# Linear attention with the heads of a pair in turn and a packed state, one product for values and gate, and constant products in the softmax attention

### What is the reference?

```python
# layer 0 attention
scores = jnp.einsum('bhid,bhjd->bhij', q, k) * norm
scores = jnp.where(causal, scores, -jnp.inf)
attn = jax.nn.softmax(scores, axis=-1)
out = jnp.einsum('bhij,bhjd->bhid', attn, v)
...
# layer 1 attention, per token, for each head
S = S + ki[..., :, None] * vi[..., None, :]
z = z + ki
num = jnp.einsum('bhd,bhde->bhe', qi, S)
den = jnp.maximum(jnp.sum(qi * z, axis=-1), 1e-06)
out = num / den[..., None]
...
gate = jax.nn.sigmoid(x @ Wg)
return out @ Wo * gate
```

### Which lines change?

The score products of a chunk alternate between the two heads of a pair, which lie on rows 0 to 63 and 64 to 127. The state product of two heads together (128 key columns by 130 value columns, of which half is used) becomes one product for each head, 64 key columns by 65 value columns, the odd head on columns 64 to 127 of the array. The weights of values (256 columns) and gate (192) lie in one tile and are applied in one product of 448 columns per tile of tokens. Constant products are added to the softmax projection's end and to the softmax attention (one before each of the 72 max units of steps 0 to 3, and 31 before turns and scores named in FILL), and those after routing go from 12 to 3, those ahead of the experts from 8 to 4.

```diff
--- before.py
+++ after.py
@@ -205,9 +205,9 @@
 
 
 
-    def __init__(self, nc, k, name, src):
-        n = src.shape[1]
-        self.nc, self.src = nc, src
+    def __init__(self, nc, k, name, *srcs):
+        n = sum(src.shape[1] for src in srcs)
+        self.nc, self.srcs = nc, srcs
         self.raw = k.sb(name, [P, 2, n])
         self.high = k.sb(name + "_high", [P, 2, n], F32R)
         self.low = k.sb(name + "_low", [P, 2, n], F32R)
@@ -215,11 +215,15 @@
         self.parts = k.sem(name + "_parts")
 
     def load(self, eng):
-        for rows, at, where in ((slice(0, P), 0, slice(0, P)), (slice(P, D), 1, slice(0, DB)), (slice(P, D), 1, slice(DB, P))):
-            eng.dma_start(self.raw[where, at, :], self.src[rows, :]).then_inc(self.landed, 16)
+        first = 0
+        for src in self.srcs:
+            cols = slice(first, first + src.shape[1])
+            first += src.shape[1]
+            for rows, at, where in ((slice(0, P), 0, slice(0, P)), (slice(P, D), 1, slice(0, DB)), (slice(P, D), 1, slice(DB, P))):
+                eng.dma_start(self.raw[where, at, cols], src[rows, :]).then_inc(self.landed, 16)
 
     def split(self, pool):
-        pool.wait_ge(self.landed, 48)
+        pool.wait_ge(self.landed, 48 * len(self.srcs))
         self.nc.gpsimd.tensor_copy(self.high[:, :, :], self.raw[:, :, :]).then_inc(self.parts, 1)
         pool.wait_ge(self.parts, 1)
         self.nc.gpsimd.tensor_tensor(self.low[:, :, :], self.raw[:, :, :], self.high[:, :, :].bitcast(F32),
@@ -454,6 +458,8 @@
 
 STEPS = [(0, c) for c in range(NQ)] + [(1, c) for c in range(NQ)] + [(2, c) for c in reversed(range(NQ))]
 BOTH = (0, 1)
+FILL = {("turn", 0): 2, ("turn", 1): 6, ("score", 0): 7, ("turn", 2): 2, ("score", 1): 4, ("score", 2): 3, ("score", 4): 7}
+FILL_MAX = range(4)
 PROBS = 4
 POOL_BANKS, HELD, B_PV = 7, 4, 7
 
@@ -671,6 +677,7 @@
                 if n:
                     stack(n - 1)
             stack(NU - 1)
+            k.keep_busy(6, B_QK)
 
         @block.vector
         def _(dve):
@@ -797,8 +804,10 @@
                 g, c = STEPS[s]
                 if what == "max":
                     qt, pairs, kc, width = arg
-                    for bank in banks:
-                        wait_for_bank(bank)
+                    wait_for_bank(banks[0])
+                    if s in FILL_MAX:
+                        k.keep_busy(1, banks[0])
+                    wait_for_bank(banks[1])
                     diagonal = kc == c
                     for at, pair in enumerate(pairs):
                         for i in range(2):
@@ -817,6 +826,7 @@
                 elif what == "turn":
 
                     wait_for_bank(banks[0])
+                    k.keep_busy(FILL.get((what, s), 0), banks[0])
                     te.wait_ge(m_chain, CHAIN * (s + 1))
                     nc.tensor.transpose(k.PS[0:SHIFT_ROWS * JT, banks[0], 0:P],
                                         mparts[:, s % 2].rearrange("p j r t -> p (j r t)").bitcast(F32), k.ident).then_inc(slot_made, 1)
@@ -825,10 +835,11 @@
                 elif what == "score":
                     slot, pairs = arg
                     tiles = key_slots(s)[slot]
-                    if slot == 0 and pairs[0] == 0:
-                        te.wait_ge(m_placed[s % 2], 16 * HG * (s // 2 + 1))
                     for bank in banks:
                         wait_for_bank(bank)
+                    if slot == 0 and pairs[0] == 0:
+                        k.keep_busy(FILL.get((what, s), 0), banks[0])
+                        te.wait_ge(m_placed[s % 2], 16 * HG * (s // 2 + 1))
                     diagonal = tiles[-1][0] >= TPQ * c
                     first = True
                     for x, pair in enumerate(pairs):
@@ -1298,7 +1309,7 @@
     v_ones = k.sem("v_ones")
     units = [(m, pair, c) for m in "kq" for pair in range(NPAIR) for c in range(NQ)]
     NU = len(units)
-    rest = [(what, t) for what in ("turn", "v", "gate") for t in range(NT)]
+    rest = [(what, t) for what in ("turn", "rows") for t in range(NT)]
     with nc.Block() as block:
         @block.sync
         def _(sp):
@@ -1331,9 +1342,8 @@
                         last = nc.tensor.transpose(k.PS[:, bank, pair * P:(pair + 1) * P],
                                                    lin["kT"][:, pair, t * P:(t + 1) * P], k.ident)
                 else:
-                    n, m = (DIM1, "v") if what == "v" else (D, "g")
-                    te.wait_ge(w[m].parts, 2)
-                    last = product_xw(nc, k.PS[:, bank, 0:n], w[m].high, w[m].low, slice(0, n),
+                    te.wait_ge(w["vg"].parts, 2)
+                    last = product_xw(nc, k.PS[:, bank, 0:DIM1 + D], w["vg"].high, w["vg"].low, slice(0, DIM1 + D),
                                       k.xT, k.xl, slice(t * P, (t + 1) * P))
                 last.then_inc(made, 1)
 
@@ -1359,10 +1369,9 @@
                 ps = k.PS[:, i % 8, :]
                 if what == "turn":
                     last = nc.scalar.activation(lin["k"][:, t, :], ps[:, 0:DIM1], ACT.Copy)
-                elif what == "v":
-                    last = nc.scalar.activation(lin["v"][:, t, :, 0:D1], ps[:, 0:DIM1].rearrange("p (h d) -> p h d", d=D1), ACT.Copy)
                 else:
-                    last = nc.scalar.activation(lin["gate"][:, t, :], ps[:, 0:D], ACT.Sigmoid)
+                    nc.scalar.activation(lin["v"][:, t, :, 0:D1], ps[:, 0:DIM1].rearrange("p (h d) -> p h d", d=D1), ACT.Copy)
+                    last = nc.scalar.activation(lin["gate"][:, t, :], ps[:, DIM1:DIM1 + D], ACT.Sigmoid)
                 last.then_inc(kept, 1)
 
 
@@ -1416,9 +1425,9 @@
                     if c >= 1:
 
                         te.wait_ge(masked, c)
-                    for odd in range(2):
-                        rows = slice(odd * D1, (odd + 1) * D1)
-                        for pair in range(NPAIR):
+                    for pair in range(NPAIR):
+                        for odd in range(2):
+                            rows = slice(odd * D1, (odd + 1) * D1)
                             last = mm(k.PS[:, B_A + odd, pair * P:(pair + 1) * P], lin["kT"][rows, pair, c * P:(c + 1) * P],
                                       lin["qT"][rows, pair, c * P:(c + 1) * P], start=True, stop=True)
                     last.then_inc(scored, 1)
@@ -1441,9 +1450,10 @@
                     if c >= 1:
                         te.wait_ge(copied, c)
                     for pair in range(NPAIR):
-                        last = mm(k.PS[:, B_S, pair * 2 * HW:(pair + 1) * 2 * HW], lin["k"][:, c, pair * P:(pair + 1) * P],
-                                  lin["v"][:, c, 2 * pair:2 * pair + 2, :].rearrange("p o d -> p (o d)"), start=c == 0 and pair == 0,
-                                  stop=pair == NPAIR - 1, skip_group_check=True)
+                        for odd in range(2):
+                            last = mm(k.PS[odd * D1:(odd + 1) * D1, B_S, pair * HW:(pair + 1) * HW],
+                                      lin["k"][:, c, pair * P + odd * D1:pair * P + (odd + 1) * D1], lin["v"][:, c, 2 * pair + odd, :],
+                                      start=c == 0 and pair == 0, stop=pair == NPAIR - 1, tile_position=(0, odd * D1), skip_group_check=True)
                     last.then_inc(stated, 1)
                 if 1 <= r < NT + 1:
                     c = r - 1
@@ -1528,7 +1538,7 @@
                     for odd in range(2):
                         rows = slice(odd * D1, (odd + 1) * D1)
                         last = nc.scalar.activation(states[rows, c % STATES, :, odd, :],
-                                                    k.PS[rows, B_S, 0:NPAIR * 2 * HW].rearrange("p (q o d) -> p q o d", q=NPAIR, o=2)[:, :, odd, :],
+                                                    k.PS[rows, B_S, 0:NPAIR * HW].rearrange("p (q d) -> p q d", q=NPAIR),
                                                     ACT.Copy)
                     last.then_inc(copied, 1)
                 if 2 <= r < NT + 2:
@@ -1600,7 +1610,7 @@
                     last = nc.tensor.matmul(count[:, :, i, 1, :], k.oneb[:, :], by_group[:, :, other, 0, :], start=False,
                                             stop=i + other == 2 * TPG - 2, skip_group_check=True)
             last.then_inc(made, 1)
-            k.keep_busy(12, 7)
+            k.keep_busy(3, 7)
 
         @block.scalar
         def _(act):
@@ -1919,7 +1929,7 @@
                               start=True, stop=True)
                 last.then_inc(turned, 1)
 
-            k.keep_busy(8, B_O + 2)
+            k.keep_busy(4, B_O + 2)
             te.wait_ge(moe["unit_made"], 1)
             for u in range(AHEAD):
                 unit(0, u)
@@ -2139,7 +2149,7 @@
                     with k.room():
                         softmax_out(nc, k, att, loads=[slots, mlp["loads"]])
             k.rows(1)
-            w = {m: Weights(nc, k, f"w1_{m}", a[f"L1_attn_W{m}"]) for m in "kqvg"}
```

(1 more changed line is left out.)

### What does the profiler show before the change?

How to read it: one execution, slowest core, us unless ns; L and a number is a source line. 1 busy time by engine, 2 the same in 40 slices (tenths; PEclk the granted TensorE clock), 3 DMA queues, 4 the chain that set the end, 5 groups by cost and what they waited for, 6 DMA issues and landing times. The chain is left out here.

```text
span 833.6 us, 14228 instructions
## 1 busy us (share of the span) xinstructions
PE 741.5 (89%) x5317; PEld 493.5 (59%) x5317; DVE 563.2 (68%) x1275; ACT 444.4 (53%) x940; POOL 115.4 (14%) x92
## 2 busy tenths in 40 slices
PE   5898788989999999999998789999887999999992
PEld 4474443343443434342484458899635799999992
DVE  5755898897999989880096674166766656666651
ACT  0465144546777777779834269522452545565540
POOL 0300000000000000000004010000150015554553
PEclk9999569797999999999999799999997989999997
DMA  6000000000000000000011000000040135555534
GB/s 178 1 1 1 8 2 1 0 3 2 2 2 2 2 1 3 2 2 2 3 31 38 1 10 1 2 2 2 2 142 1 39 73 98 100 120 109 100 35 99
DMA packets 29142, 25.44 MB, mean 31 GB/s; under 512 B 7336, under 2 KB 26798, under 8 KB 28974
## 3 DMA queue, kind: packets, MB, share of 16 engines
q1 hardware_dynamic: 19812, 18.19, 7.9%
q0 software_dynamic: 6912, 4.72, 5.3%
q10 hardware_dynamic: 2352, 1.63, 0.7%
HBM read 18.04 MB, written 7.86 MB: 31 GB/s over the span
## 5 line engine op out<-in xcount | busy, mean ns | idle before, releaser
L880 DVE TENSOR_REDUCE pmax<-PS 128x1 f32<-128x512 f32 (+3 forms) x432 | 252.3, 651 | 30.5 <-PE PS L806 19.3
L919 ACT ACTIVATE probs<-PS 128x512 f32<-128x512 f32 x408 | 212.2, 612 | 97.9 <-PE PS L840 66.2
L806 PE MATMUL PS<-ks,qs 48*128 48x512 f32 (+2 forms) x480 | 107.0, 477 | 11.9 <-DVE pmax L880 7.2
L866 PE MATMUL PS<-probs,v 128*32 128x512 f32 (+1 forms) x960 | 115.2, 562 | 1.5 <-ACT o L922 1.4
L840 PE MATMUL PS<-qs,ks 50*128 50x512 f32 (+1 forms) x480 | 96.6, 441 | 9.8 <-DMA qs<-mT 5.2
L806 PEld LDWEIGHTS PS<-ks,qs 48*128 48x128 f32 x480 | 48.3, 205 | 94.1 <-DVE pmax L880 51.7
L1872 POOL DMA_INDIRECT row_sums<-expert_out,slot_index x48 | 77.4, 1613 | 120.7 <-DVE expert_out L1963 90.6
L361 POOL TENSOR_SCALAR xn<-h,mv,rstd 128x192 f32<-128x192 f32 x8 | 9.6, 1198 | 500.9 <-DVE rstd L390 400.5
L840 PEld LDWEIGHTS PS<-qs,ks 50*128 50x128 f32 x480 | 47.9, 200 | 48.2 <-ACT probs L919 18.3
L1910 PE MATMUL PS<-wo_parts,hid_high 128*128 128x384 f32 x240 | 70.1, 362 | 5.8 <-issue 4.8
L1970 DVE SCALAR_TENSOR_TENSOR hid_low<-PS,hid_high 128x320 fp32r<-128x320 f32 x96 | 45.1, 487 | 25.5 <-ACT hid_high L2069 24.9
(11 more groups left out here) (283 smaller groups left out, 1254.5 us busy)
## 6 DMA issues: line engine op xcount, KB each, us to landing
wo<-in_L_ffn_wo SPq DMA_DIRECT2D x8, 576.0 KB, 4.5
wi<-in_L_ffn_wi SPq DMA_DIRECT2D x8, 384.0 KB, 3.6
wi<-in_L_ffn_wi SPq DMA_DIRECT2D x16, 192.0 KB, 4.3
xn<-in_pe ACTq DMA_DIRECT2D x4, 384.0 KB, 6.1
row_sums<-h SPq DMA_DIRECT2D x2, 768.0 KB, 9.6
out<-row_sums SPq DMA_DIRECT2D x2, 768.0 KB, 5.8
qs<-mT SPq DMA_DIRECT2D x48, 4.0 KB
row_sums<-expert_out,slot_index POOLq DMA_INDIRECT x48, 3.6
```

Source lines behind the costliest of these rows:

```text
L806: mm = nc.tensor.matmul(k.PS[:, banks[i], at * width:(at + 1) * width], qs[rows, 2 * g + pair, qt * P:(qt + 1) * P], ks[rows, 2 * g + pair ...
L866: mm = nc.tensor.matmul(k.PS[HROW * j:HROW * (j + 1), B_PV, start:start + cols], v[:, kt, row:row + HROW], probs[n % PROBS][:, j, at:at + ...
L880: nc.vector.tensor_reduce(row[:, heads, kc], k.PS[:, bank, 0:width * len(pairs)].rearrange("p (a n) -> p a n", n=width), AX.X, ALU.max).th ...
L919: nc.scalar.activation(dst, src, ACT.Exp, scale=SCALE).then_inc(exped, 1)
```

### How fast was the old version?

| what | us |
|---|---|
| median of 3 timed runs | 848.87 |
| lowest, highest | 836.18, 849.24 |
| the profiled execution: time, span | 835.8, 833.6 |
| busy PE, VectorE, ScalarE | 741.5, 563.2, 444.4 |
| all constant products (113), PE busy | 56.1 |
| the 8 constant products ahead of the experts, at 661.91, in the chain that ended last | 1.89 |

### What happened to the run time?

Slower: a run takes 0.85% more time than it did.

The kernel after takes 849.94 us (median of 20 runs, 839.45 to 859.95); the kernel before, run beside it, 842.59 us (median of 20, 836.12 to 849.24). The ratio is 1.0085, 95% interval 1.0058 to 1.0113: slower by 0.85%, 7 us. A ratio is taken from executions within 1.5% of the fastest of their kernel alone, so it need not be the ratio of the medians beside it. The profiled execution of after was a long one, 857.46 us: the clock fell to its lower level at 70 us, in projections whose code the two kernels share, and 10.3 us of its length had come before the softmax attention began. So each stretch of it is given with its clock.

The account below looks back on a forecast made before the run. TensorE was taken to bound the linear stages, VectorE most of the early softmax attention; 9 us outside and 5 inside it, 14 off the profiled 835.8, gave 822. Predicted 824 us, range 812 to 838.

Parts of the forecast that it names:

- must mostly fit into waits for banks: Softmax attention: 103 constant products of 0.2 us at full clock (22 us) must mostly fit into waits for banks.
- 5 us won in the end: Softmax attention: 5 us net gain from the higher clock with constant products, between 12 won and 6 lost.
- The other half of the idea: Softmax attention: a higher clock pays only in stretches where TensorE is full at low clock, about 4 us each.
- Alternating the scores of a pair: Linear attention: the two heads overlap more, at most about 0.2 us a round; ScalarE's copy leaves some 0.1.
- The state product by heads: Linear attention: the state takes 0.5 us a round; four half-width products should cost the same or 0.2 less.
- The linear attention: Alternating scores and the split state product together: 2 to 5 us less, likeliest 3.
- Values and gate in one product: Value and gate products: ten matmuls per tile at 1.14 us become five at about 0.99; 2 to 3 us less over 16 tiles.
- Constant products after routing and ahead of the experts: With three after routing about 3 us go, later matmuls may take one back; four fewer ahead of experts save 0.9.
- the 9 us forecast there: Gain summed outside the softmax attention: linear attention, values and gate, routing and the start of the experts.
- The strongest way to the other side: Softmax attention: clock stays low, constant products take 0.42 us each in VectorE's chain, stage loses 25 us, time about 860; slower 0.04.

### Why was the prediction wrong?

The forecast was 824 us, faster; the kernel after took 849.9 against 842.6 before, a ratio of 1.0085 (1.0058 to 1.0113).

**Main cause: the 72 constant products before the max units of the softmax attention, at 0.15 us each after what their clock gives back.** The attention goes through 12 steps; in steps 0 to 3 there are 72 max units, score products whose row maxima VectorE reads, and one constant product stands in front of each. Taking only these 72 out of the kernel after gave 839.1 us, 10.9 less, a ratio to before of 0.9993 (0.9951 to 1.0034). Adding all constant products of the softmax part to the kernel before, and nothing else, gave 846.9 us (1.0067, 1.0027 to 1.0107). Doubling the 72 gave 860.4 us, 10.4 more.

The traces place only a part of this. From the first max unit to the end of step 3 the kernel before took 96.3 us at a clock of 0.75, the kernels with the 72 products 99.9 at 1.00, and the profiled execution of the kernel after, in which the clock had fallen at 70 us, 107.7 at 0.90. The fastest executions also lie close together, 836.1 us before and 839.5 after. How the rest of the 7 us comes about, and whether the products have a hand in where the clock falls, stays open.

**The step that failed: "must mostly fit into waits for banks".** The prediction had VectorE bounding most of the early softmax attention, and took it that TensorE, which waits there for banks, has room for 22 us of constant products, with 5 us won in the end. It had priced the waits at the low clock and the products at the high one, without asking which engine is full once both are as planned. In steps 2 and 3 at full clock TensorE was busy 70.7 of 71.6 us and VectorE 62.4. With the products in, TensorE bounds the stretch; one more of them per unit, at the same clock, added 0.18 us of its 0.21.

Besides, each product stands behind the wait for its unit's first bank, so it cannot use that wait; whether one ahead of it would cost less was not tried. And there was less clock to win than forecast: it stood at 0.50 from 90 to 100 us, but at 0.75 over steps 0 to 3.

The other half of the idea came true: the mean clock of a run rose from 0.932 to 0.964 with these products alone. It just bought less than it cost: the stretch of steps 2 and 3 took 69.8 us at clocks of 0.77 and 0.83 without them and 71.6 us at 1.00 with them. No run has the stretch at full clock without them. VectorE alone is busy 62.4 us in it, so it could not be shorter than that: the clock is worth at most 7.4 us there (69.8 less 62.4) and the products cost at most 9.2 (71.6 less 62.4), both estimates.

Over a whole run the granted clock rose with the work put in, from a mean of 0.932 to 0.964. The Trainium skill, "TensorE: Matmul & The Clock Gate", section "Part 1: The HAM clock gate", states that the clock is throttled by default and that "activity releases the throttle"; these means agree. One stretch does not: in the profiled execution of the kernel after the clock stood at 0.50 from 70.1 to 117.9 us while TensorE was busy 46.4 of these 47.8 us, and there the measurement decides.

**Alternating the scores of a pair: 0.1 us a round forecast, nothing found.** The eight instructions fill 0.64 us after and filled 0.65 before. The prediction held that ScalarE's copy would limit the gain; in fact there was none to limit, as the two row halves overlapped already in the old order: products of the two halves start 0.01 us apart in both.

**The state product by heads: "the same or 0.2 less" forecast, 0.13 us a round more found.** The products themselves are shorter, 0.38 us for 0.50, but between the output product (full array) and the state product (half the columns) the weight load stands idle 0.23 us in every round. With the old state product put back and all else kept, the round went from 3.58 to 3.45 us and the 16 rounds from 59.3 to 57.6. The linear attention was forecast at 3 us less and takes 1.6 more. The Trainium skill, "TensorEngine Tiling (Array Packing)", section "Key Properties", states that changing the tiling mode drains TensorE, and the 0.23 us of idle time in the trace agree with it.

**Values and gate in one product: 2 to 3 us forecast, 2.0 found in the products (18.8 to 16.8 us) and 1.7 in their stage.** The mechanism held; the matmul of 448 columns takes 0.207 us, not 0.198.

**Constant products after routing and ahead of the experts: 3 to 4 us forecast, about nothing found.** VectorE's wait after routing fell by 2.6 us, as forecast. But the stretch from dispatch to the experts' first output tile grew by 3.1 to 3.3 us, at a granted clock of 0.68 for 0.81. With the old counts put back the kernel took 844.6 us, a ratio of 1.0043 (1.0001 to 1.0085), which overlaps the interval of the kernel after, and the clock ahead of the first tile stayed at 0.67 in its profile. So the low clock there is not owed to the cut alone, and whether the cut gains or loses stays open.

Outside the softmax attention everything cancels: with its constant products removed, the kernel with all the rest of the change stands at 1.0011 (0.9963 to 1.0058), and the trace of that kernel and the one of before, alike in their clock through the softmax attention, stand 0.2 us apart at the last output tile. Of the 9 us forecast there, 2.5 came from routing and 1.7 from values and gate; the state product (1.7) and the start of the experts (3.1) gave them back.

The strongest way to the other side that was named, products that run at the low clock for lack of effect and cost 25 us, came in part and in some executions only. Steps 0 and 1 took 26.5 us before at a clock of 0.61, 28.3 to 28.4 with the products at 1.00, and 36.1 with them in the profiled execution of the kernel after, whose clock was 0.50 until 117.9 us. In the other profiles with one product per unit they ran at full clock, and cost their time at it.

### What carries over to other kernels?

Constant products that hold up TensorE's clock are free only where TensorE is idle at the full clock, not where it waits at the low one: take the stretch's TensorE time, scale it to the full clock, add the constant products at their full price, and compare with the engine that bounds the stretch. Put them where all else waits for something long (a turn, a transfer); a burst there cost nothing that could be measured here, one in each of 72 short units cost 11 us. Before splitting a product into array halves, ask what stands before it in the same round: a change of the used part of the array cost 0.23 us here, more than the 0.12 us that the halves saved.

### What did the runs show of the hardware?

- Between a full-array product and one on half the columns (128*64) the weight load stood idle for 0.23 us at full clock; with full-array products on both sides there was no such gap. Between a constant product (full array) and a score product on 48 rows the loads were 0.32 us apart, where 512 columns take 0.21.
- Products on the two row halves of the array overlap as well when two of the same half follow each other first: 0.65 us for eight instructions in the one order, 0.64 in the other.
- The same kernel spreads by 13 to 20 us from run to run, with the mean granted clock: of the kernel after, 839.45 us at a clock of 0.969 and 859.95 at 0.936. Mean clock is no measure across kernels: the kernel before took 835.6 us at 0.938.
- The same instructions with the same waits met a different clock: behind a wait of 1.50 us for VectorE at about 69 us, in shared code, it fell to its lower level in three of the eight profiles and held in five. Once fallen, it stayed at 0.50 for 10 us in one of them and for 47.8 us in another, with TensorE busy 46.4 of the 47.8:

```profile
70.10:117.90 47.80, 46.43 (x152) 20.75 (x152) 24.64 (x40) 8.38 (x11) 0.00 (x0) 0.50 0.01 4
```
